# Attention head scores as four row tiles in four PSUM banks, with B and C projected two sequences ahead and a shorter expert ranking

## The edit

The scores of the four heads are taken as four row tiles of 32 rows each, straight from the rotated B and C, each head in a PSUM bank of its own; the padded copy Bm is gone, and weighing the scores with E is one VectorE (DVE) operation instead of two. The projections of B and C for sequence k+2 go to the same four banks, after the weighing of sequence k, and the scores of k+1 wait until DVE has read them. Rotated B and C have two buffers, and POOL rotates k+2 after it has masked the distances of k+1. The layer norm's last step moves from DVE to ACT, which writes its result straight into its place. Ranking reads PSUM directly and carries its counts through a matrix product; a sequence is routed two steps after its scores instead of three. At the start, 4 of the 13 fills of the routing memory are sent at the loads of the inputs, and ACT scales the output weights and copies the cumulative sums, with the scaling of a bias moved to step 2.

```diff
         Zb = ps[:, 0, :]
-        BCb = ps[:, 1:3, :].rearrange("p a b -> p (a b)").rearrange("p (f t) -> p f t", t=L)
-        S0b = ps[:, 3:5, :].rearrange("p a b -> p (a b)").rearrange("p (h t) -> p h t", t=L)
-        S1b = ps[:, 5, :].rearrange("p (h t) -> p h t", t=P)
+        Rb = ps[:, 1, :]
+        BCb = ps[:, 2:6, 0:L]
+        Sb = ps[:, 2:6, 0:3 * P]
...
 
+            for q in range(4):
+                sp.wait_ge(s_hid[q], 16)
+            sp.wait_ge(s_w, 16)
+            sp.wait_ge(s_fr, 2)
+            xf = xg.rearrange("(q p n) f -> q p n f", p=P, n=FILL)
+            for q in range(4):
+                sp.dma_start(xf[q], filler[:, :, :]).then_inc(s_fill, 16)
...
-            sp.wait_ge(s_fr, 2)
-            xf = xg.rearrange("(q p n) f -> q p n f", p=P, n=FILL)
-            for q in range(NROW // (P * FILL)):
-                sp.dma_start(xf[q], filler).then_inc(s_fill, 16)
+            for q in range(4, NROW // (P * FILL)):
+                sp.dma_start(xf[q], filler[:, :, :]).then_inc(s_fill, 16)
...
             def rotate(b):
                 pool.wait_ge(s_uv, 2 * b + 2)
-                if not isinstance(b, int) or b > 0:
-                    pool.wait_ge(s_S, b)
-                    pool.wait_ge(s_bm, 4 * b)
-                gp.tensor_tensor(R[:, 0::2, :], U[:, 0::2, :], V[:, 1::2, :], ALU.subtract).then_inc(s_rope, 1)
-                gp.tensor_tensor(R[:, 1::2, :], V[:, 0::2, :], U[:, 1::2, :], ALU.add).then_inc(s_rope, 1)
-
...
             def step(k):
                 if live(k, -1):
                     rms_rows(k - 1)
                 if live(k, 1):
-                    rotate(k + 1)
+                    distances(k + 1)
+                    scale_identity(k + 1)
                 if live(k, -1):
                     ln_rows(k - 1)
-                if live(k, 1):
-                    distances(k + 1)
+                if live(k, 2):
+                    rotate(k + 2)
                 if live(k, 1):
                     diagonal(k + 1)
                 if live(k, -1):
                     low_part(k - 1)
-                if live(k, -3):
-                    route_rows(k - 3)
+                if live(k, -2):
+                    route_rows(k - 2)
 
...
+            ac.activation(spare[:, :], expA[:, 0:1], ACT.Sin, scale=0.0).then_inc(s_A, 1)
+            act.wait_ge(s_rw, 64)
+            for c in range(2):
+                ac.mul(wout[:, c, :], wout[:, c, :], vecs[:, 8 + c:9 + c]).then_inc(s_wo, 1)
...
-            act.wait_ge(s_rw, 64)
-            act.wait_ge(s_one, 2)
-            ac.mul(b2p[0:1, :, :], b2a[0:1, :, :], WS).then_inc(s_b2, 1)
-            ac.mul(b2h[32:33, :, :], b2a[32:33, :, :], WS).then_inc(s_b2, 1)
+            def bias_high():
+                act.wait_ge(s_one, 2)
+                ac.mul(b2p[0:1, :, :], b2a[0:1, :, :], WS).then_inc(s_b2, 1)
+                ac.mul(b2h[32:33, :, :], b2a[32:33, :, :], WS).then_inc(s_b2, 1)
...
-            def mask(b):
-                act.wait_ge(s_rope, 2 * b + 2)
-                if not isinstance(b, int) or b > 0:
-                    act.wait_ge(s_S, b)
-                else:
-                    act.wait_ge(s_cst, 9)
-                for h in range(H):
-                    rows = slice(HALF * h, HALF * h + HALF)
-                    ac.copy(Bm[rows, h, :, :], R[rows, 0:2, :]).then_inc(s_bm, 1)
...
+            def normal_rows(b):
+                act.wait_ge(s_nmr, b + 1)
+                for j in range(2):
+                    ac.activation(hid[:, 2 * b + j, 0:P], x1p[:, j, :], ACT.Identity, scale=rstd[:, j:j + 1],
+                                  bias=nmr[:, j:j + 1]).then_inc(s_x1, 1)
...
             def step(k):
                 if live(k, -1):
                     squares(k - 1)
-                if live(k, -1):
                     copy_yT(k - 1)
                 if live(k, 1):
                     gate(k + 1, 0)
-                if live(k, 1):
-                    mask(k + 1)
+                    exponentials(k + 1)
+                if live(k, -1):
+                    normal_rows(k - 1)
+                    copy_x1T(k - 1)
                 if live(k, 1):
                     gate(k + 1, 1)
-                if live(k, -1):
-                    copy_x1T(k - 1)
-                if live(k, 1):
-                    exponentials(k + 1)
-                if live(k, -3):
-                    lay_rows(k - 3)
-                if live(k, -1):
-                    keep_rows(k - 1)
+                if live(k, -2):
+                    lay_rows(k - 2)
                 if live(k, 1) or k == NE - 1:
                     split_high(k + 1)
+                if k == 2:
+                    bias_high()
 
...
             def weigh(b):
-                dve.wait_ge(s_S, b + 1)
-                dve.wait_ge(s_Em, 2 * b + 2)
+                dve.wait_ge(s_S, 4 * b + 4)
+                dve.wait_ge(s_Em, EM * b + EM)
                 if b > 0:
                     dve.wait_ge(s_pv, b)
-                v.tensor_tensor(Pm[:, :, 0:2, :].rearrange("p h a t -> p h (a t)"), S0b,
-                                E[:, :, 0:2, :].rearrange("p h a t -> p h (a t)"), ALU.mult).then_inc(s_P, 1)
-                v.tensor_tensor(Pm[:, :, 2, :], S1b, E[:, :, 2, :], ALU.mult).then_inc(s_P, 1)
+                v.tensor_tensor(Pm[:, :, :, :].rearrange("p h a t -> p h (a t)"), Sb,
+                                E[:, :, :, :].rearrange("p h a t -> p h (a t)"), ALU.mult).then_inc(s_P, 1)
 
...
-            def norm_out(b):
+            def shift_rows(b):
                 dve.wait_ge(s_rstd, 2 * b + 2)
-                if not isinstance(b, int) or b > 0:
-                    dve.wait_ge(s_x1T, b)
-                    dve.wait_ge(s_xrow, b)
-                for j in range(2):
-                    v.tensor_scalar(x1[:, j, :], x1p[:, j, :], mv[:, j, 0:1], rstd[:, j:j + 1],
-                                    ALU.subtract, ALU.mult).then_inc(s_x1, 1)
-
...
-            def positions(b):
-
-                dve.wait_ge(s_rk, b + 1)
-                v.tensor_copy(LR[:, 2 * NE:6 * NE], ps[:, 6, 0:4 * NE]).then_inc(s_rkc, 1)
-                dve.wait_ge(s_rkc, b + 1)
-                if isinstance(b, int) and b == 0:
-                    dve.wait_ge(s_cst, 16)
-                else:
-                    dve.wait_ge(s_pos, NPOS * b)
-                n = NPOS * b
-                v.tensor_tensor(pos[:, 0, :], LR[:, 2 * NE:3 * NE], cnt[:, 0, :], ALU.add).then_inc(s_pos, 1)
-                v.tensor_tensor(cnt[:, 1, :], LR[:, 4 * NE:5 * NE], cnt[:, 0, :], ALU.add).then_inc(s_pos, 1)
-                dve.wait_ge(s_pos, n + 2)
-                v.tensor_tensor(pos[:, 1, :], LR[:, 3 * NE:4 * NE], cnt[:, 1, :], ALU.add).then_inc(s_pos, 1)
-                v.tensor_tensor(cnt[:, 0, :], LR[:, 5 * NE:6 * NE], cnt[:, 1, :], ALU.add).then_inc(s_pos, 1)
-                dve.wait_ge(s_pos, n + 3)
-                v.tensor_tensor(pq[:, :, :, :], o12[:, :, :, :], pos[:, :, :].rearrange("p (o j) e -> p o j e", o=1)
-                                .broadcast_to([P, 2, 2, NE]), ALU.mult).then_inc(s_pos, 1)
-                dve.wait_ge(s_pos, n + 5)
-                v.tensor_reduce(pf[:, :], pq[:, :, :, :].rearrange("p c j e -> p (c j) e"), AX_X, ALU.add).then_inc(s_pos, 1)
-
...
+            def positions(b):
+
+                dve.wait_ge(s_rk, b + 1)
+                n = NPOS * b
+                if b > 3:
+                    dve.wait_ge(s_xg[b % 4], 64 * (b // 4))
+                v.tensor_tensor(pq[:, :, :, :], o12[:, :, :, :], Rb[:, 2 * NE:4 * NE].rearrange("p (o j e) -> p o j e", o=1, j=2)
+                                .broadcast_to([P, 2, 2, NE]), ALU.mult).then_inc(s_pos, 1)
+                dve.wait_ge(s_pos, n + 1)
+                v.tensor_reduce(pf[:, :], pq[:, :, :, :].rearrange("p c j e -> p (c j) e"), AX_X, ALU.add).then_inc(s_pos, 1)
+                dve.wait_ge(s_pos, n + 2)
+                v.tensor_copy(posu[:, b % 4, :], pf[:, :]).then_inc(s_pos, 1)
 
...
             def step(k):
-                if live(k, 1):
-                    turn(k + 1)
-                if k == -1:
-                    table(2)
-                    table(3)
-                    dve.wait_ge(s_rw, 64)
-                    for c in range(2):
-                        v.tensor_scalar(wout[:, c, :], wout[:, c, :], vecs[:, 8 + c:9 + c], None, ALU.mult).then_inc(s_wo, 1)
-                if live(k, -2):
-                    keep_logits(k - 2)
                 if live(k, 0):
                     weigh(k)
-                if live(k, -3):
-                    positions(k - 3)
                 if live(k, 1):
                     gate(k + 1, 0)
                 if live(k, -1):
                     norm(k - 1)
+                if live(k, 2):
+                    turn(k + 2)
                 if live(k, -1):
-                    norm_out(k - 1)
-                if live(k, -3):
-                    give_positions(k - 3)
+                    shift_rows(k - 1)
                 if live(k, -2):
```

(169 more changed lines are left out.)

133 lines of the change are left out of this document (66 added, 67 removed).

## The program it belongs to

```python
proj = hidden @ W_in                     # z, x, B, C, dt (8 x 256 tokens, 128 wide)
dt = softplus(dt + dt_bias); alpha = exp(dt * -exp(A_log)); gamma = 0.5 * dt
theta = cumsum(dt)[..., None] * inv_freq
B, C = rope(B, theta), rope(C, theta)    # per head: 64 wide, 32 pairs
# per token: h = alpha*h + 0.5*dt*alpha*outer(B_prev, x_prev) + gamma*outer(B, x); y = C . h
y = rms_norm(y * silu(z)) * norm_weight
x = layernorm(hidden + y @ W_out)
logits = x @ router_w + router_b         # best 2 of 8 experts, weights renormalised
out = shared_ffn(x) + sum_over_best_2(weight * expert_ffn(x))    # 128 -> 512 -> gelu -> 128
return layernorm(x + out)
```

## Where the time went without the edit

| | before |
|---|---|
| time, median of 3 | 339.9 us (338.02 to 339.95) |
| profiled execution's own time | 341.79 us |
| span of the profile | 339.9 us |
| PE busy | 256.4 us (75%), 2033 instructions |
| PEld busy | 219.3 us (65%) |
| DVE busy | 234.3 us (69%), 617 instructions |
| ACT busy | 183.7 us (54%), 464 instructions |
| POOL busy | 194.2 us (57%), 236 instructions |
| chain that ended last, by engine | PE 37%, POOL 22%, issue 15%, DVE 13%, DMA 5%, ACT 5% |
| mean DMA traffic | 90 GB/s |

### Profiler output for the unedited kernel

How to read it: one execution, slowest core, us unless ns; L and a number is a source line. 1 busy time by engine, 2 the same in 40 slices (tenths; PEclk the granted TensorE clock), 3 DMA queues, 4 the chain that set the end, 5 groups by cost and what they waited for, 6 DMA issues and landing times.

```text
span 339.9 us, 6777 instructions
## 1 busy us (share of the span) xinstructions
PE 256.4 (75%) x2033; PEld 219.3 (65%) x2033; DVE 234.3 (69%) x617; ACT 183.7 (54%) x464; POOL 194.2 (57%) x236
## 2 busy tenths in 40 slices
PE   3886098989877959879495658099999999999100
PEld 3874076878765848668384546088888888899100
DVE  0137433785898959698784869858777777878590
ACT  2125963665735437282551646046776767675453
POOL 8142426557664895868774766301565656564281
PEclk9999587999997987959787576769999999999955
DMA  7006799903030200203020011101222222210613
GB/s 208 0 2 187 215 418 412 355 11 123 2 123 0 81 16 18 78 0 94 4 70 24 32 34 39 59 17 50 74 76 71 71 65 85 69 29 17 232 32 93
DMA packets 22038, 30.45 MB, mean 90 GB/s; under 512 B 2960, under 2 KB 16983, under 8 KB 22004
## 3 DMA queue, kind: packets, MB, share of 16 engines
q1 hardware_dynamic: 18800, 25.04, 22.3%
q0 software_dynamic: 2496, 4.27, 3.8%
q10 hardware_dynamic: 708, 0.72, 0.7%
HBM read 15.88 MB, written 15.04 MB: 91 GB/s over the span
## 4 chain that ended last, share of the span: by engine, by line
PE 37%; POOL 22%; issue 15%; DVE 13%; DMA 5%; ACT 5%; SPq 0%; POOLq 0%; ACTq 0%; DVEq 0%
POOL routed_rows L529 7%; PE ps L1391 4%; POOL E L489 3%; PE ps L1390 3%; PE ps L1232 3%; PE ps L1392 3%; PE ps L1334 3%; POOL DI L472 3%; PE ps L1335 3%; PE ps L1336 3%; PE ps L1247 3%; PE ps L1180 2%; POOL routed_results L553 2%; DMA cosT<-routed_results 2%; PE ps L1351 2%
## 5 line engine op out<-in xcount | busy, mean ns | idle before, releaser
L553 POOL DMA_INDIRECT routed_results<-cum,idall x46 | 47.7, 1037 | 47.7 <-ACT cum L741 39.6
L1391 PE MATMUL ps<-w2p,U 128*128 (+1 forms) x248 | 49.1, 225 | 0.1
L1390 PE MATMUL ps<-w2p,V 128*128 (+1 forms) x248 | 48.8, 224 | 0.0
L1392 PE MATMUL ps<-w2p,U 128*128 (+1 forms) x248 | 48.5, 222 | 0.0
L1043 DVE TENSOR_TENSOR V<-dt,U 128x512 f16<-128x512 f32 x62 | 43.1, 696 | 2.1
L489 POOL TENSOR_TENSOR E<-E,DI 128x512 f32<-128x512 f32 x16 | 22.3, 1416 | 33.7 <-ACT E L644 33.7
L1041 DVE CAST U<-dt 128x512 f16<-128x512 f32 x62 | 27.4, 442 | 19.4 <-PE ps L1392 17.5
L529 POOL DMA_INDIRECT routed_rows<-rows,posu x32 | 31.8, 994 | 10.0 <-issue 7.3
L733 ACT ACTIVATE dt<-ps,bcur 128x256 f32<-128x256 f32 x92 | 36.2, 483 | 0.4 <-PE ps L1336 0.4
L1232 PE MATMUL ps<-R,Bm 128*128 128x256 f32 x128 | 31.0, 397 | 0.0
L636 ACT COPY Bm<-R 32x512 f32<-32x512 f32 x32 | 19.7, 615 | 19.6 <-POOL R L463 19.0
(11 more groups left out here) (225 smaller groups left out, 733.0 us busy)
## 6 DMA issues: line engine op xcount, KB each, us to landing
routed_rows<-rows SPq DMA_DIRECT2D x13, 660.0 KB, 12.3
cum<-routed_rows SPq DMA_DIRECT2D x23, 132.0 KB
w1r<-in_w SPq DMA_DIRECT2D x9, 256.0 KB
w2r<-in_w SPq DMA_DIRECT2D x9, 256.0 KB
cum<-cum_rows SPq DMA_DIRECT2D x4, 512.0 KB, 6.1
dt<-cum_rows SPq DMA_DIRECT2D x4, 512.0 KB, 6.3
hid<-in_hidden SPq DMA_DIRECT2D x4, 256.0 KB, 5.5
cosT<-routed_results SPq DMA_DIRECT2D x2, 512.0 KB, 6.2
```

The costliest lines, as they stand in the source:

```text
L553: gp.indirect_dma_start(out=yk, out_offset=bass.IndirectOffsetOnAxis(ap=idall[:, r, s:s + 1], axis=0), in_=yr[:, r % 4, s, :], in_offset=None,
L1390: te.matmul(to, gl[:, par, c0:c0 + P], w2e[:, f, 0, :], start=False, stop=False)
L1391: te.matmul(to, gh[:, par, c0:c0 + P], w2e[:, f, 1, :], start=False, stop=False)
L1392: m = te.matmul(to, gh[:, par, c0:c0 + P], w2e[:, f, 0, :], start=False, stop=(f == FC - 1))
```

## Measured

Run time went down by 2.7%.

The kernel after takes 330.27 us (median of 4 runs, 329.35 to 330.84), against 338.96 us (median of 4, 337.39 to 339.95) for the kernel before, run beside it. The ratio is 0.9733, 95% interval 0.9696 to 0.9771: 8.7 us faster, about half of what was forecast.

A forecast was written before the change was run, and what follows sets the result against it. GpSimd was taken to set the pace. Gains of 12 to 14 us (five steps), 1 to 2 each (first two), 4 to 6 (start) and 1 to 2 (end) were summed as 18 to 20: 322 us, range 312 to 332.

The forecast's parts named there:

- The largest term: Five steps from the third on: 17.5 us each against 20.3, so some 12 to 14 us gained.
- The start: Up to the first weighing at 51.84 us: bias scaling and padded copies go, table load earlier; 4 to 6 us sooner.
- the faster scores: Scores on TensorE: said to unload an engine that does not set the steps, and to count for little by themselves.
- The first two steps: The two steps without routing: each expected to become perhaps 1 to 2 us shorter.
- The steps with routing: Steps from the third on: GpSimd's 3.3 us wait for ScalarE's exponentials goes, leaving about 17 us, taken as 17.5.
- The strongest way to the other side: Shared banks loop weighing, projection, VectorE's turn and next scores, catching ranking; steps of 21 us or more, about 346 us; slower 0.03.
- The end: After the last sequence: one routing already inside the steps and a shorter ranking, 1 to 2 us gained.

## Looking back

### Why the prediction was right on the direction and half wrong on the reasons

The kernel became 8.7 us faster, where 322 us and so some 17 us had been forecast. The largest term failed; that the time lay near half of the forecast is no proof of the mechanism.

**The start came out in size, and only in part for the reasons given.** The forecast gave 4 to 6 us up to the first weighing (the product of a sequence's scores with the exponentials E), from taking the bias scaling off ScalarE ahead of the first gate, the padded copies of B, and an earlier table load. The first weighing moved from 51.84 to 45.88 us, 6.0 us. With the bias scaling put back alone it came at 48.43 us and the kernel took 334.5 us, so 2.5 us of the six are that scaling. The padded copies did not stand on the chain that ended last: in the kernel before they were done at 43.6 us, while TensorE was busy with projections until the scores began at 46.4. On that chain stood the scores themselves, whose two groups took 3.45 and 1.80 us there and take 1.15 and 0.65 us since the change. GpSimd's subtraction of the diagonal, whose exponentials stood behind the copies in ScalarE's order, ended at 49.9 us, only 1.9 us ahead of the weighing. So the faster scores, which the forecast counted for little, were needed for the whole of the 6.0 us; what they, the copies and the table load are worth here was not measured one by one, and the size is in part luck.

**The first two steps held in sum.** A step is the time from one sequence's weighing to the next's. The forecast took 1 to 2 us off each of the two without routing; they fell by 0.4 and 2.6 us.

**The steps with routing did not get shorter, and that is the step of the prediction that failed.** The forecast saw GpSimd wait 3.3 us a step for ScalarE's exponentials, took that wait away and put the step at 17.5 us, GpSimd's remaining work and a little more. The wait did go (0.1 us in all after the change), but a new one of 4.0 us came in the same engine, and the five steps from the third weighing to the eighth took 96.8 us against 95.0 before. In the kernel before a sequence was ranked and routed three steps after its scores, on results of the step before; the change made it two, and so the choice of experts, the rank on TensorE, the positions and the routing all follow one another inside one step. That closes a loop: GpSimd's routing waits for the positions, and the layer norm's factor (rstd) that DVE needs ahead of the choice stands behind that routing in GpSimd's order. From one routing to the next this loop takes 20.15 us. A second one lies beside it, since the rank stands in TensorE's order ahead of the next scores. With rank, positions and routing put back by one step and all else of the change kept, five steps took 80.6 us and the kernel 312.4 us, 0.9224 of the kernel before instead of 0.9733. That is the main cause of the small gain: the change's other parts bring the step down to 16.1 us, near GpSimd's own work as the forecast had it, and the earlier ranking takes it back to a mean of 19.4 over the five.

**The sums were loose as well.** The forecast took 20.3 us for each of these five steps before, from two of them; all five were 95.0 us, 19.0 on the mean, so that 17.5 us a step would have gained 7.5 us and not 12 to 14. And its terms (12 to 14, twice 1 to 2, 4 to 6, 1 to 2) add up to 19 to 26 us, not to the 18 to 20 that it used.

**Work off the path made the first loop as long as it is.** The forecast gave DVE's choice and ranking no time in a step, and took every engine but GpSimd as not setting it. In the kernel after, the operations of the choice that read two operands from SBUF (the on-chip memory) lie beside GpSimd's rotation and its diagonal subtraction, and four of them take 0.6 to 1.2 us instead of 0.17. With rotation and subtraction cut to two columns, which leaves out that part of the computation, they took 0.17 us, five steps took 80.2 us and the kernel 307.2 us, although neither operation stood on the chain of waits and GpSimd still waited 2.1 us or more a step for the positions. In the kernel before the same contention was there, but it fell on splitting weights (1.7 us instead of 0.68) and on the norm's last step, as this row of the kernel before shows, beside a subtraction of GpSimd from 151.11 to 154.06 us:

```profile
151.19 1.73 DVE L990 SCALAR_TENSOR_TENSOR sc<-w1r,sc 128x512 f16<-128x512 f32 x1
```

So the step is order and contention together: either one taken away brings it to 16 us.

The Trainium skill, "SBUF — State Buffer", section "Who interferes with whom", says that a VectorE instruction with two SBUF inputs contends with a GpSimd instruction that reads SBUF, that the ports which they share are an exclusive lock, and that the order of issue decides who is blocked. The traces agree: the logits, with one input in PSUM (TensorE's result memory), took 0.16 us and the reduction 0.17 us beside the rotation, while the difference with two inputs from SBUF took 0.91 us, and 0.17 us without the rotation; it started at 119.87 and ended at 120.78 us, when the rotation's second half had ended at 120.75.

**The strongest way to the other side named the wrong loop.** The forecast's main doubt was the banks that scores, B and C share, which chain weighing, projection, DVE's turn (the products with cosine and sine) and the next scores. With that sharing kept and only the ranking later, the step was 16.1 us, so the sharing does not hold the steps at 20. That DVE's ranking would be caught in a loop was foreseen there, with a low chance. The forecast's 346 us for that case do not follow from steps of 21 us: against the 20.3 us that the forecast started from, five such steps are 3.5 us more, and the gains at the start would stay.

**The end.** The forecast gave 1 to 2 us behind the last step; from the eighth weighing to the last routing it is 38.2 us against 38.9, so 0.7. Of the 11.0 us between the two profiled spans 3.3 lie behind that, most of them (2.6) in the final gathering, whose instructions are the same; the medians differ by 8.7 us only, and this part was not followed up.

What stays open: how much each loop is worth alone. With only the routing put back by one step GpSimd's wait was gone and the kernel took 0.9536 of the kernel before, but its runs spread over 8 us; in the one that was profiled, the chain of waits then ran through TensorE and DVE, at about 20 us in two of the five steps, and that is all that shows the second loop's length. Nor was the worth of the row tiles alone measured.

### What to carry to other kernels

Before a stage of a software pipeline is moved one step nearer to its producer, write down the loop that it closes over all engines in their program order; a shorter lag can put a whole chain of small operations inside one step. When a wait goes away, cost the step by the longest remaining loop and not by the busiest engine. In such a loop, cost small DVE operations at the length they have beside GpSimd's long ones, and place them where GpSimd is not reading SBUF.

### What the runs showed of the hardware

TensorE's clock fell in the new wait. The four heads' first score products, 16 products of 32 rows by 256 columns, as TensorE's rows in order of time show them at the first sequence and in a steady step:

```profile
40.86 1.15 PE L1192 MATMUL ps<-R 32*128 32x256 f32 x16 [1.19 <-issue]
...
127.89 2.09 PE L1192 MATMUL ps<-R 32*128 32x256 f32 x16
```

and the granted clock (third number from the end; 1.00 is the level of 2.4 GHz) of two stretches, one without and one with the wait for the ranking:

```profile
60.00:80.00 20.00, 16.34 (x123) 13.04 (x122) 17.29 (x33) 11.62 (x32) 17.76 (x23) 1.00 0.35 106
120.00:140.00 20.00, 13.44 (x90) 10.89 (x90) 15.84 (x36) 8.44 (x24) 14.86 (x19) 0.74 0.14 41
```

In the steady step TensorE stood idle for 4.6 us ahead of the rank. The granted clock was 1.00 from 119 to 121 us, ahead of that wait, 0.53 in it (121 to 125.5 us), and 0.50, the level of 1.2 GHz, from 127.9 to 131 us, where the scores took nearly twice the time; from 132 us on, with TensorE at work again, it was 1.00. The scores stand on the loop through TensorE, so there the wait cost 0.9 us more. With the ranking put back by one step, the same products took 1.15 us in the fourth to the seventh sequence; with GpSimd's two operations cut short and TensorE's wait at 2.1 us, they still took 2.09 us in the last four.

At the full clock (1.00 in both stretches), the 16 products that took 3.45 us with padded rows before took 1.15 us as row tiles, a third.
